# Sparse attention on eight cores: the shift of the keys, the block means and three small sums placed elsewhere, and ScalarE makes the differences of one more unit

**Trace summary.** The page is one execution under the profiler, slowest core; times in us unless marked ns, Lnnn a source line. Parts: engine busy times, 40 slices in busy tenths (PEclk is TensorE's granted clock), DMA queues, the critical chain, the costliest instruction groups (busy, mean ns, idle before and its releaser), DMA issues. The chain is left out here.

```text
span 1094.2 us, 20526 instructions; the slowest of 8 cores (1074.5 to 1094.2 us)
## 1 busy us (share of the span) xinstructions
PE 969.6 (89%) x6726; PEld 840.8 (77%) x6822; DVE 834.6 (76%) x1580; ACT 774.8 (71%) x2154; POOL 590.5 (54%) x766
## 2 busy tenths in 40 slices
PE   5577898989999989989998799999999998988698
PEld 4366788888898888878998688888899997845443
DVE  4444898798789878876888479988997889686544
ACT  3356897879688978576876669897887876543343
POOL 1240575767676757564757358666765756371000
PEclk9567999899999998688888889999988887588799
DMA  3033123303140423013310423042213320000000
GB/s 91 15 90 70 40 51 77 87 23 73 37 99 8 99 60 75 2 31 76 75 33 1 91 60 87 5 102 54 60 39 79 76 70 2 10 20 1 5 6 10
DMA packets 39482, 54.40 MB, mean 50 GB/s; under 512 B 11280, under 2 KB 29136, under 8 KB 39248
## 3 DMA queue, kind: packets, MB, share of 16 engines
q1 hardware_dynamic: 39216, 52.78, 20.9%
q10 hardware_dynamic: 160, 0.30, 0.1%
HBM read 5.85 MB, written 1.05 MB: 6 GB/s over the span
## 5 line engine op out<-in xcount | busy, mean ns | idle before, releaser
L1224 PE MATMUL bank<-kv_part,pick 128*128 128x256 f32 x1536 | 275.6, 319 | 11.5 <-DVE k_selected L1385 10.6
L1224 PEld LDWEIGHTS bank<-kv_part,pick 128*128 128x128 f32 x1536 | 227.0, 210 | 26.3 <-issue 17.8
L1203 PE MATMUL bank<-v_block_mean,prob_t 128*128 128x34 f32 x1536 | 211.2, 285 | 7.6 <-ACT prob_t L988 3.1
L1203 PEld LDWEIGHTS bank<-v_block_mean,prob_t 128*128 128x128 f32 x1536 | 209.6, 211 | 10.8 <-issue 9.4
L437 POOL TENSOR_TENSOR v_prod<-v_sel,exps 128x512 f32<-128x512 f32 x128 | 134.6, 1052 | 79.1 <-DVE o_tok L1465 70.7
L875 ACT ACTIVATE v_sel<-bank 128x256 f32<-128x256 f32 x256 | 114.2, 446 | 70.4 <-PE bank L1224 68.0
L1366 DVE TENSOR_REDUCE c_scores<-bank 128x2 f32<-128x512 f32 (+1 forms) x192 | 131.6, 686 | 33.3 <-PE bank L1165 28.8
L1465 DVE TENSOR_REDUCE o_tok<-v_prod 128x128 f32<-128x896 f32 (+1 forms) x120 | 139.9, 1178 | 8.2 <-POOL v_prod L435 7.2
L973 ACT ACTIVATE below_max<-bank,c_scores 128x256 f32<-128x256 f32 x256 | 111.7, 509 | 38.1 <-DVE c_scores L1366 37.7
L1385 DVE TENSOR_TENSOR k_selected<-bank,tok_queries 128x256 f32<-128x256 f32 x256 | 104.2, 417 | 44.9 <-ACT v_sel L875 44.0
L996 ACT ACTIVATE pick<-bank 128x512 fp32r<-128x512 f32 x192 | 124.2, 647 | 15.2 <-PE bank L1189 9.9
(11 more groups left out here) (269 smaller groups left out, 1961.3 us busy)
## 6 DMA issues: line engine op xcount, KB each, us to landing
q_stack<-q_parts SPq DMA_DIRECT2D x256, 128.0 KB, 2.3
k_stack<-k_part SPq DMA_DIRECT2D x256, 32.0 KB, 1.9
prev_keys<-tok_keys SPq DMA_DIRECT2D x32, 63.5 KB
prev_values<-tok_values_gates SPq DMA_DIRECT2D x32, 63.5 KB
w_in<-attn_w SPq DMA_DIRECT2D x4, 396.0 KB, 3.5
q_parts<-moe_w SPq DMA_DIRECT2D x1, 1024.0 KB, 6.2
conv_w_raw<-conv_w SPq DMA_DIRECT2D x2, 288.0 KB, 4.6
tokens_dram<-tokens SPq DMA_DIRECT2D x2, 256.0 KB, 2.1
```

The costliest lines, as they stand in the source:

```text
L1203: last = mm(PV[:, i * VW:(i + 1) * VW], prob_t[k % 2][:, tile_cols(f * len(tiles) + i)], vc[g][:, f, head, :], start=f == 0, stop=f == nk - 1)
L1224: last = mm(GA[n % 2][:, t * 2 * GD:(t + 1) * 2 * GD], pick[k % 2][:, tile_cols(f * len(tiles) + j - tiles[0])], cols, start=f == 0 and a ...
```

**Timings so far.**

- median of 3 runs: 1090.97 us (1090.06 to 1096.67)
- profiled execution: 1095.96 us, span of its slowest core 1094.2 us
- spans of the cores: 1074.5 to 1094.2 us
- mean granted TensorE clock, cores 0 to 3 / 4 to 7 (medians): 0.879 / 0.921
- busy over the span (core 0): PE 89%, DVE 76%, ACT 71%, POOL 54%
- 225 to 250 us (the start of an odd group): PE 21.99, DVE 22.82, ACT 19.90, POOL 16.17 us busy
- 250 to 275 us: PE 24.50, DVE 22.20, ACT 23.16, POOL 17.05 us busy
- DVE at the softmax, mean each: own sum, its scaling, gate clamp: 153, 410, 209 ns (x16)

**Task.**

```python
def nsa(x, Wq, Wk, Wv, Wg, Wo):          # H = 8 heads, DH = 32, blocks of C = 4 tokens
    ...
    kc = kb.mean(3)
    vc = vb.mean(3)                      # means of each block of 4
    sc = jnp.einsum('bhsd,bhnd->bhsn', q, kc) * scale
    pc = msoftmax(sc, cmask[None, None])
    oc = jnp.einsum('bhsn,bhnd->bhsd', pc, vc)
    ...
    top_idx = jax.lax.top_k(sel_scores, NSEL - 1)[1]      # the best other block
    idx = jnp.concatenate([own_idx, top_idx], axis=-1)
    ...
    sf = jnp.einsum('bhsd,bhskd->bhsk', q, sk) * scale    # own block and best block
    of = jnp.einsum('bhsk,bhskd->bhsd', msoftmax(sf, fmask), sv)
    ...
    sw = jnp.einsum('bhsd,bhsjd->bhsj', q, kw) * scale    # the token and the one before it
    ow = jnp.einsum('bhsj,bhsjd->bhsd', msoftmax(sw, ...), vw)
    g = jax.nn.sigmoid(x @ Wg)...
    o = g[..., 0:1] * oc + g[..., 1:2] * of + g[..., 2:3] * ow
    return o.transpose(0, 2, 1, 3).reshape(b, s, H * DH) @ Wo

def layernorm(x, g, b, eps=1e-05):
    m = x.mean(-1, keepdims=True)
    v = jnp.var(x, axis=-1, keepdims=True)
    return (x - m) * jax.lax.rsqrt(v + eps) * g + b
```

**Patch.** The layer norm subtracts the mean in one instruction from the sum and drops the instruction that made the mean. The shift of the keys becomes a part of its own with a semaphore of its own, and stands between the stack copies: in even groups ahead of the last head's, after a feed-forward ahead of the last two; the shift of the values stays where it was. In the first group of an image (even) POOL makes the block means and the first two local products before the low part of the values. The sum of the own block's scores is made right after local sum 3 on DVE, and its scaling by a quarter on POOL before the window scores. The clamp of the gates is made in step 11 of the group itself. In odd groups ACT makes the differences of unit 0. The weighted sums of even groups are spread over steps 5 to 10 instead of 6 to 10.

```diff
@@ -84,9 +84,8 @@
     v = nc.vector
     if 0 in parts:
         chain(v.tensor_reduce(ln.stat[:], src, X_AXIS, ALU.add))
-        chain(v.tensor_scalar(ln.mean[:], ln.stat[:], 1.0 / D, None, ALU.mult))
     if 1 in parts:
-        chain(v.tensor_tensor(ln.xc[:], src, spread(ln.mean[:], D), ALU.subtract))
+        chain(v.scalar_tensor_tensor(out=ln.xc[:], in0=spread(ln.stat[:], D), scalar=-1.0 / D, in1=src, op0=ALU.mult, op1=ALU.add))
         if centred is not None:
             v.sem_inc(centred, 1)
         chain(v.scalar_tensor_tensor(out=ln.hn[:], in0=ln.xc[:], scalar=1.0 / D, in1=ln.xc[:], op0=ALU.mult, op1=ALU.mult))
@@ -114,7 +113,6 @@
 
     def __init__(self, sb, tag, squares=None):
         self.stat = sb(f"ln_stat_{tag}", [P, TILES], F32)
-        self.mean = sb(f"ln_mean_{tag}", [P, TILES], F32)
         self.var = sb(f"ln_var_{tag}", [P, TILES], F32)
         self.rstd = sb(f"ln_rstd_{tag}", [P, TILES], F32)
         self.xc = sb(f"ln_centred_{tag}", [P, TILES, D], F32)
@@ -525,7 +523,7 @@
             centred gained qk_split tok_copied k_low v_low scored max_ready below_ready
             hot_ready first_done pick_ready gathered sel_copied k_prod_ready k_sel_ready
             turned prob_ready cmp_done cmp_copied local_prod local_ready c_step ex_in ex_out gate_in_ready
-            den_ready window_ready share_step v_prod_ready o_ready y_added vc_step vc_ready prev_moved
+            den_ready window_ready share_step v_prod_ready o_ready y_added vc_step vc_ready prev_k_moved prev_v_moved own_summed
             aux_written0 aux_written1 aux_copied0 aux_copied1 aux_free0 aux_free1
             f_split f_split2 f_normed f_biased f_added
             moe_w1_loaded tokens_loaded0 tokens_loaded1 moe_small_split moe_split moe_split2
@@ -645,10 +643,20 @@
 
         LOCAL_SUMS = [{1: [0], 2: [1], 4: [3, 4]}, {2: [1], 4: [2], 5: [3, 4]}]
         LATE_LOCAL_SUMS = [{2: [2]}, {0: [0]}]
-        SUMS = [{6: [0], 7: [1, 2], 8: [3, 4], 9: [5], 10: [6, 7]}, {6: [0], 7: [1, 2], 8: [3], 9: [4], 10: [5, 6], 11: [7]}]
-        SOFTMAX_AT = 2
+        SUMS = [{5: [0], 6: [1], 7: [2], 8: [3, 4], 9: [5], 10: [6, 7]}, {6: [0], 7: [1, 2], 8: [3], 9: [4], 10: [5, 6], 11: [7]}]
+        STACKED_FIRST, STACKED_FIRST_AFTER_FFN = (3, 4), 2
+
+        SOFTMAX_AT, GATES_AT = 2, 11
 
         SPINS = [{0: 6}, {}]
+
+        def differences_on_act(gi, k):
+
+            return unit(k)[2] == 2 or (gi % GROUPS == GROUPS - 1 and k == 0)
+
+        def own_scores(g):
+
+            return by_r(c_sc[g][:, 1])[:, :, BLK - 1, :]
 
         def weigh_tile(eng, gi, g, j):
 
@@ -670,10 +678,10 @@
                     sp.wait_ge(m["f_added"], s * BATCH)
                     load_ffn(sp, io, st, s)
 
-                def stack(gi, units_before):
+                def stack(gi, units_before, heads):
 
                     sp.wait_ge(m["qk_split"], gi + 1)
-                    for head in range(GH):
+                    for head in heads:
                         if units_before:
                             sp.wait_ge(m["scored"], gi * UNITS - UNITS + (head + 1) * len(UNIT_TILES))
                         src = slice(head * DH, (head + 1) * DH)
@@ -682,17 +690,24 @@
                             sp.dma_start(ks[dst, head, :].bitcast(F32), k_part[i % 2][src, :].bitcast(F32)).then_inc(m[f"qk_moved{head}"], 16)
                             sp.dma_start(qs[dst, head, :].bitcast(F32), q_part[i // 2][src, :].bitcast(F32)).then_inc(m[f"qk_moved{head}"], 16)
 
-                def shift(gi, g):
+                def shift(dst, src, moved):
+
+                    for half in range(HALVES):
+                        end = half * BLK + BLK - 1
+                        sp.dma_start(dst[1:P, half, :], src[0:P - 1, end, :]).then_inc(m[moved], 16)
+                    sp.dma_start(dst[0:1, 1, :], src[P - 1:P, BLK - 1, :]).then_inc(m[moved], 16)
+                    sp.dma_start(dst[0:1, 0, :], src[0:1, 0, :]).then_inc(m[moved], 16)
+
+                def shift_keys(gi):
+
+                    sp.wait_ge(m["tok_copied"], gi * TILES + TILES)
+                    shift(prev_k, tok_k[:, :, :], "prev_k_moved")
+
+                def shift_values(gi, g):
 
                     if gi >= 2:
                         sp.wait_ge(m["v_prod_ready"], (gi - 1) * TILES)
-                    sp.wait_ge(m["tok_copied"], gi * TILES + TILES)
-                    for dst, src in ((prev_k, tok_k[:, :, :]), (prev_v[g], tok_vg[gi % 3][:, :, 0:GD])):
-                        for half in range(HALVES):
-                            end = half * BLK + BLK - 1
-                            sp.dma_start(dst[1:P, half, :], src[0:P - 1, end, :]).then_inc(m["prev_moved"], 16)
-                        sp.dma_start(dst[0:1, 1, :], src[P - 1:P, BLK - 1, :]).then_inc(m["prev_moved"], 16)
-                        sp.dma_start(dst[0:1, 0, :], src[0:1, 0, :]).then_inc(m["prev_moved"], 16)
+                    shift(prev_v[g], tok_vg[gi % 3][:, :, 0:GD], "prev_v_moved")
 
                 def load_tokens(b):
 
@@ -708,20 +723,25 @@
 
                 for head in range(GH):
                     sp.sem_inc(m[f"qk_moved{head}"], 16)
-                stack(0, False)
+                stack(0, False, range(GH))
+                shift_keys(0)
                 for gi in range(GIS):
                     if gi == GIS - 2:
                         sp.wait_ge(m["w_split2"], LAYERS)
                         load_tokens(0)
-                    shift(gi, gi % GROUPS)
+                    shift_values(gi, gi % GROUPS)
                     if gi % PER_LAYER == PER_LAYER - GROUPS and gi + GROUPS < GIS:
                         layer(layer_of(gi) + 1)
                         if layer_of(gi) % FFN_EVERY == 0 and layer_of(gi):
                             ffn_weights(layer_of(gi) // FFN_EVERY)
                     if gi + 1 < GIS:
-                        stack(gi + 1, True)
+                        first = STACKED_FIRST_AFTER_FFN if has_ffn(gi - 1) else STACKED_FIRST[(gi + 1) % GROUPS]
+                        stack(gi + 1, True, range(first))
+                        shift_keys(gi + 1)
+                        stack(gi + 1, True, range(first, GH))
                 moe_weights()
                 sp.wait_ge(m["tokens_loaded1"], 16)
+                sp.wait_ge(m["prev_v_moved"], GIS * 16 * 4)
 
 
             @block.gpsimd
@@ -740,10 +760,25 @@
                     pool.wait_ge(m["tok_copied"], gi * TILES + TILES)
                     g_.tensor_tensor(kv[g][1][:, :, 1, :], tok_vg[gi % 3][:, :, 0:GD], kv[g][0][:, :, 1, :].bitcast(F32), ALU.subtract).then_inc(m["v_low"], 1)
 
+                def values_and_products(gi, g):
+
+                    if g:
+                        low_values(gi, g)
+                    if gi == 1:
+                        pool.wait_ge(m["local_ready"], BLK + 1)
+                    elif gi:
+                        pool.wait_ge(m["o_ready"], (gi - 1) * TILES)
+                    mean_values(gi, g)
+                    for i in range(BLK + 1):
+                        if i == 2 and g == 0:
+                            low_values(gi, g)
+                        local_product(gi, g, i)
+
                 def mean_values(gi, g):
 
                     if gi >= GROUPS:
                         pool.wait_ge(m["cmp_copied"], gi * UNITS - UNITS + 1)
+                    pool.wait_ge(m["tok_copied"], gi * TILES + TILES)
                     v4 = tok_vg[gi % 3][:, :, 0:GD].rearrange("p (f r) n -> p f r n", f=HALVES)
                     tmp = v_prod[0][:, 0:BLK * GD].rearrange("p (f r n) -> p f r n", f=HALVES, n=GD)
                     g_.tensor_tensor(tmp, v4[:, :, 0:2, :], v4[:, :, 2:4, :], ALU.add).then_inc(m["vc_step"], 1)
@@ -776,33 +811,35 @@
                     deviation(f_gb[:, 0, :])
                     g_.tensor_tensor(st.x[b][:], st.x[b][:], f_b2.unsqueeze(1).to_broadcast([P, TILES, D]), ALU.add).then_inc(m["f_biased"], 1)
 
-                def local_scores(gi, g):
+                def local_product(gi, g, i):
 
                     keys, queries = (t[:].rearrange("p (f r) n -> p f r n", f=HALVES) for t in (tok_k, tok_q[g]))
-                    for i in range(BLK + 1):
-                        if i == 2 and gi % GROUPS == GROUPS - 1:
-                            out = gi - GROUPS
-                            if has_ffn(out):
-                                ffn_deviation(layer_of(out) // FFN_EVERY, image_of(out))
-                            else:
-                                attention_deviation(out // GROUPS + BATCH)
-                        if i >= 2:
-                            pool.wait_ge(m["local_ready"], gi * (BLK + 1) + i - 1)
-                        if i == BLK - 1 and gi:
-                            pool.wait_ge(m["ex_in"], gi)
-                        if i < BLK:
-                            q = queries[:, :, i, :].unsqueeze(2).to_broadcast([P, HALVES, i + 1, GD])
-                            k = keys[:, :, 0:i + 1, :]
```

(58 more changed lines are left out.)

**Outcome.** Change in run time: -3.9%.

| | before | after |
|---|---|---|
| median | 1093.82 us of 4 runs (1090.06 to 1097.31) | 1049.64 us of 4 runs (1048.78 to 1050.43) |
| spans of the cores in the profiled execution | 1074.5 to 1094.2 us | 1039.7 to 1048.7 us |
| median span, cores 0 to 3 / 4 to 7 | 1089.7 / 1080.0 us | 1044.0 / 1040.1 us |
| granted clock, the same | 0.879 / 0.921 | 0.938 / 0.942 |

The ratio is 0.9607, with a 95% interval of 0.9567 to 0.9647: some 44 us less, 4% (41 us against the 1091.0 and 1090.5 us that the kernel before took in 12 and 6 later executions, beside the experiments). It was forecast at 1078 us with 1063 as the lower end; the way was right, the size missed by a factor of three.

A forecast was written before the change was run, and what follows sets the result against it. TensorE was taken to bound the attention phase. Some 14 us of its waits, plus 2 to 4 us of clock, less an unsized loss to a lower clock, made 13 us net: 1078 us, range 1063 to 1091.

The forecast's parts named there:

- Where the kernel is bound: Attention phase: TensorE bounds it, 24.3 to 24.5 of 25 us busy; only stalls near group starts, about 2.5 us, can be gained.
- The stall of even groups: Shifted-key product waits 6.45 us, VectorE 1.66, TensorE 1.68; issuing the keys' shift ahead of the last head's stack copies removes it.
- The term that was mis-sized: TensorE's waits on selected products and key parts, 9.7 + 8.7 us: some 14 of these 18.4 us should go.
- the clock behind the stalls: Lower granted clock after a stall (0.77 in the 10 us after 290) may give back 2 to 4 us more.
- a toll for a lower clock: TensorE without pauses may be granted a lower clock, as at 0.81 in long stretches; no separate size given.
- The stall of odd groups: TensorE waits 1.60 us for selected products behind VectorE; about 1.6 us less VectorE work there removes nearly the whole stall.
- The strongest way to the other side: Fuller TensorE stretches lengthen the 0.81 grant, costing about 15 us; exponentials 1 us later in odd groups; about 1103 us; slower 0.08.
- The work moved to ScalarE: Some 1.4 us of work added to ScalarE, in odd groups, meets its idle time one step later.

**Why the prediction was right in its way and wrong in its size.**

The main cause of the gain is one wait, which makes 28 to 31 of the 41 to 44 us. GpSimd's product of queries and shifted keys waited on a semaphore that also counted the copies of the shifted values, which it doesn't read. The values' copies were issued last and took 6.1 us of the queue, GpSimd waited 44.1 us in 7 waits (core 4), VectorE stood behind it, and TensorE behind VectorE, 11.7 us in all; then TensorE's clock was granted at 0.50 for 3.4 to 10.2 us at a time. With that wait split in two and nothing else changed the kernel took 1061.1 us in place of 1090.5; with the change as it is but that wait for both and the keys' copies late, it took 1077.6 in place of 1049.6 (measured at another time). The rest of the change is worth some 13 us (1077.6 in place of 1090.5).

Point by point:

- **Where the kernel is bound.** It was said that TensorE bounds it and that only the stalls near the starts of groups can be gained. That held: on core 4 even groups without a feed-forward near fell from 47 to 51 us to 44.4, and odd ones stayed at 52 to 53 wherever no drop of the clock had lain in them.
- **The stall of even groups.** It was said to go, and it went: 6.45 us of GpSimd's wait, 1.66 of VectorE's and 1.68 of TensorE's, all to nothing. But it was put down to the place of the keys' copies in the queue. With the keys' copies back behind all others and only their own semaphore kept, the kernel took 1055.8 us, and most of the gain stayed. This step was right by luck, since the change split the semaphore too. The row of the product before named the copies of the values (prev_values) as what ended the wait of an instruction that reads the keys (prev_keys).
- **The term that was mis-sized.** The forecast took 14 us of TensorE's waits on core 0 (8.7 us of them in all were for the keys), added 2 to 4 us for the clock behind the stalls, and came to 13 us after a toll for a lower clock. The even groups' stall and its clock together measured 28 to 31 us. Two things were left out. The rows of one core list only some of the waits (8.7 us in 4 on core 0, 11.7 in 6 on core 4, while GpSimd waited in 7 groups). And the clock was far more than 2 to 4: with the stalls left in place and filled with idle matmuls, which ended every drop in even groups away from the feed-forwards (on cores 4 to 7, 17 of 20 such places had one before, none then), the kernel took 10 us less (1080.9 us), and the drops of odd groups were left. The toll of a lower clock never came. The drops also fell on other groups on each core, and the time is that of the slowest: its span lay 7 to 9 us above the mean of the eight cores before, and 5 after.
- **The stall of odd groups.** It was expected to go nearly whole, through 1.6 us less on VectorE. It went from 1.60 to 0.96 us, and TensorE's waits for the selected products are 8.4 us after 9.7. An odd group without a drop is as long as it was. What this part gained is the drops: with only the keys' shift moved and its wait split, a stall of 1.64 us was still followed by a lower clock on some cores, and that group took 54.8 us; with 0.96 us no drop followed, and it took 52.9. In odd groups away from the feed-forwards, on cores 4 to 7, a drop lay in 10 of 20 places before, in 7 with only the wait split, and in none with the shift undone and all the rest of the change kept. No run put the small sums back alone; with the differences back on VectorE still none of the 20 had a drop, so they aren't what ended these.
- **The strongest way to the other side.** It was said that fuller TensorE stretches would be granted less clock. The opposite came: the granted clock of cores 0 to 3 rose from 0.879 to 0.938. In the execution that was profiled before, they show 0.81 for long stretches (418 to 578 us on core 0, with a break), between the two levels of 1.2 and 2.4 GHz, and after, none. The Trainium skill, "TensorE: Matmul & The Clock Gate", Part 1, tells of a limiter that takes a whole die to 13/16 of the clock under dense matmuls on three of its cores. The level and the die as a unit agree with the trace before (0.81 on all of cores 0 to 3, never on 4 to 7), but no core shows it in the profiled execution of the denser kernel after or of any variant of either, so density alone didn't set it off there. It isn't the main cause of the gain either: on cores 4 to 7, which never show it, the median span fell from 1080.0 to 1040.1 us, by 39.9, where it fell by 45.7 on cores 0 to 3.
- **The work moved to ScalarE.** The differences of one more unit were said to be free there. They were: with them back on VectorE the kernel took 1054.8 us, not less.

What stays open: the 13 us of the rest are not split among the small sums, GpSimd's new order and the weighted sums of even groups. The differences on ScalarE are some 5 of them by a comparison whose intervals touch, and which may hold chance.

**What to carry to other kernels.**

Read the releaser of a wait against what the waiting instruction reads: a transfer that it doesn't read, on a shared semaphore, is a wait that can be taken off it, once the instruction that does read the transfer waits for it. And price a TensorE stall with the clock behind it: look at the granted clock in the 10 us after it and at how many matmuls fit there, and count the stalls over all groups and on more than one core before they go into a sum. Compare busy times on cores that were granted the same levels of the clock: here core 0 said 37.8 us of shorter matmuls, and core 5, without the stretches at 0.81, 15.2. A part undone in a kernel must be undone with its semaphores, or the run answers another question than the one asked.

**What the runs showed of the hardware.**

A stall of TensorE of 1.62 us (at 233 us on core 4 before) was followed by a granted clock of 0.50 (1.2 GHz) for 3.4 us, and one of 1.70 us (at 292 us) by 6.8 us of it. But the length of a stall alone doesn't tell: on the same core stalls of 1.53 us (at 336 us) and 2.32 us (at 843 us) were followed by none, and in the kernel after, next to a feed-forward, 10.2 us at 0.50 began at a stall of 0.84 us (at 599 us). The 0.92 to 0.96 us that the change left in odd groups was followed by none in four groups of core 4. The Trainium skill, "TensorE: Matmul & The Clock Gate", Part 1, says that the clock gate goes by how busy the engine has lately been; the filled stall agrees, for 14 matmuls of 1.69 us in all, with 1.05 us of idle time left, kept the clock at 1.00. Also not expected: a copy that moves one partition's row (line 694 of the kernel before) held the issuing queue for 3.30 and 3.06 us, right behind two copies of 127 partitions, where its neighbour (line 695) took 0.59.
